# Four-stage layernorm, linear, layernorm sandwich: bf16 weight copies in scratch, and a longer chunk-by-chunk end

**Profiler page.** The page is one execution under the profiler, slowest core; times in us unless marked ns, Lnnn a source line. Parts: engine busy times, 40 slices in busy tenths (PEclk is TensorE's granted clock), DMA queues, the critical chain, the costliest instruction groups (busy, mean ns, idle before and its releaser), DMA issues.

```text
span 2160.9 us, 25525 instructions; the slowest of 8 cores (2135.5 to 2160.9 us)
## 1 busy us (share of the span) xinstructions
PE 1955.0 (90%) x9160; PEld 867.3 (40%) x9160; DVE 997.5 (46%) x1457; ACT 554.5 (26%) x781; POOL 163.4 (8%) x313
## 2 busy tenths in 40 slices
PE   5799999999997987999999898899999999999930
PEld 1144444444443433445443343344544444444410
DVE  2545555521456556631145655652114444511366
ACT  4333332111333334111133333311122111111110
POOL 2011010000000000000000000000000000001100
PEclk8699999999998998999999899899999999999965
DMA  9467765555899897554589899655458999948988
GB/s 157 78 123 133 130 127 89 96 98 93 183 233 245 170 225 191 90 97 79 98 207 236 210 211 229 164 100 102 73 123 203 242 246 241 229 79 141 197 275 285
DMA packets 109278, 352.63 MB, mean 163 GB/s; under 512 B 12384, under 2 KB 12384, under 8 KB 109152
## 3 DMA queue, kind: packets, MB, share of 16 engines
q0 software_dynamic: 44496, 166.38, 48.3%
q1 hardware_dynamic: 64656, 184.61, 26.0%
HBM read 425.03 MB, written 92.27 MB: 239 GB/s over the span
## 4 chain that ended last, share of the span: by engine, by line
PE 62%; DMA 22%; DVE 8%; ACT 3%; issue 3%; SPq 1%; DVEq 0%; POOL 0%; ACTq 0%; POOLq 0%
PE P_ L297 58%; DMA zr_<-zd 15%; DMA xr_<-yd 4%; DVE xr_ L422 3%; ACT sqb_ L600 2%; PE psE_ L297 1%; DMA out<-xr_ 1%; DMA U_<-xT 1%; DVE U_ L442 1%; DVE zr_ L419 1%; DVE U_ L440 1%; DVE zr_ L417 1%; DMA yd<-xr_ 1%; PE P_ L308 1%; SPq L701 1%
## 5 line engine op out<-in xcount | busy, mean ns | idle before, releaser
L297 PE MATMUL P_<-U_,w_ 128*128 128x512 bf16 x8192 | 1839.2, 385 | 67.8 <-ACT sqe_ L588 40.4
L297 PEld LDWEIGHTS P_<-U_,w_ 128*128 128x128 bf16 x8192 | 805.1, 99 | 1085.8 <-issue 151.6
L391 DVE TENSOR_TENSOR accS_<-accS_,zst_ 128x512 f32<-128x512 f32 x186 | 128.5, 691 | 490.4 <-ACT sqe_ L588 489.2
L587 ACT ACTIVATE zst_<-P_,bis 128x512 bf16<-128x512 f32 x192 | 131.2, 683 | 617.4 <-PE P_ L297 442.4
L417 DVE TENSOR_TENSOR zr_<-zr_,mb_ 128x1024 bf16<-128x1024 bf16 x96 | 66.4, 691 | 265.6 <-DMA zr_<-zd 265.1
L588 ACT ACTIVATE sqe_<-P_,bis 128x512 bf16<-128x512 f32 x256 | 174.3, 681 | 0.0
L404 DVE TENSOR_TENSOR accQ_<-accQ_,sqe_ 128x512 f32<-128x512 f32 x248 | 169.8, 685 | 0.0
L624 ACT CAST U_<-xr_ 128x1024 bf16<-128x1024 f32 x64 | 66.9, 1045 | 355.8 <-DVE xr_ L422 355.8
L665 POOL DMA_DIRECT2D w_<-wF x144 | 76.0, 528 | 921.0 <-PE P_ L297 447.2
L587 ACT ACTIVATE U_<-P_,bis 128x512 bf16<-128x512 f32 x64 | 44.0, 687 | 375.1 <-PE P_ L308 328.8
L662 POOL DMA_DIRECT2D w_<-wA x128 | 68.0, 533 | 935.6 <-PE P_ L297 915.5
(11 more groups left out here) (66 smaller groups left out, 418.2 us busy)
## 6 DMA issues: line engine op xcount, KB each, us to landing
w_<-wF POOLq DMA_DIRECT2D x144, 544.0 KB, 8.4
w_<-wA POOLq DMA_DIRECT2D x128, 512.0 KB, 5.6
xr_<-xT SPq DMA_DIRECT2D x64, 512.0 KB, 10.2
yd<-xr_ SPq DMA_DIRECT2D x64, 512.0 KB, 7.7
xr_<-yd SPq DMA_DIRECT2D x64, 512.0 KB, 8.4
out<-xr_ SPq DMA_DIRECT2D x64, 512.0 KB, 6.3
zd<-zst_ SPq DMA_DIRECT2D x96, 256.0 KB, 5.4
zr_<-zd SPq DMA_DIRECT2D x96, 256.0 KB, 11.2
```

The lines of the kernel that those rows point to most:

```text
L297: m = t.matmul(bank[:], wt[:, q * 128:(q + 1) * 128], col(U[c], k), start=(k == 0), stop=(k == KT - 1 and kind != "F"))
L391: held(v.tensor_add(tgt, tgt, src))
L587: a.activation(z, P[n % 4][:], AF.Identity, bias=b)
```

**Starting point.**

| | before |
|---|---|
| time, median of 3 | 2166.72 us |
| the profiled execution: time, span | 2162.45 us, 2160.9 us |
| TensorE matmul busy | 1955.0 us (90%) |
| VectorE, ScalarE busy | 997.5 us (46%), 554.5 us (26%) |
| weight loads to SBUF, first matrix | 128 of 512 KB |
| weight loads to SBUF, second matrix | 144 of 544 KB |
| HBM read, written | 425.03 MB, 92.27 MB |
| chain that ended last | PE 62%, DMA 22%, DVE 8%, ACT 3% |

**Task.**

```python
x = x + layernorm(layernorm(x) @ W.T + b)                 # x: 16384 tokens x 4096, W: 4096 x 4096
h = layernorm(x)
base = h @ W_base.T + b_base                              # W_base: 4096 x 4096
# 8 experts of rank 16, the best two of each token weighted by softmax
lora = einsum("ter,eor,te->to", einsum("td,erd->ter", h, lora_A), lora_B, w) * 2.0
x = x + layernorm(base + lora)
```

**Modification.**

`SKEW` goes from 8 to 12. While the first matrix's blocks 16 to 31 lie in SBUF in stage 0, SyncE writes their bf16 form to a scratch tensor in HBM; stage 1 takes these 16 blocks first and reads them from scratch, and blocks 0 to 15 after them from f32. The second matrix's blocks 20 to 31 are written in stage 2 and read from scratch in stage 3, where each is used, and read, once for chunk 2 and once for chunk 3. A weight buffer is refilled only after its copy is written. `FOLD` is False, so the code under it does not run; `PA`, `FIN_A`, `FIN_B` and `P2A` reproduce the step numbers of before.

```diff
-SKEW = 8
+SKEW = 12
+SCR_A = 16
+SCR_F = 12
+FOLD = False
...
-    stage(1, "A", (2, 3), (0, 1))
+    stage(1, "A", plain[OC - SCR_A:] + plain[:OC - SCR_A], (2, 3), (0, 1))
...
+    wsA = nc.dram_tensor("wsA", [max(SCR_A, 1), 2, 128, 2048], BF16, kind="Internal").ap()
+    wsF = nc.dram_tensor("wsF", [max(SCR_F, 1), 2, 128, 2176], BF16, kind="Internal").ap()
...
+        def kept(i):
+
+            s, ls, kind, oc, chunks = STEPS[i]
+            return s == 0 and oc >= OC - SCR_A or kind == "F" and s == 2 and oc >= OC - SCR_F
...
                     o = j - NW
+                    if o >= 0 and kept(o // 2):
+                        g.wait_ge(w_kept[o % NW], 16 * KEPT_BY[o])
...
+                    elif s == 1 and oc >= OC - SCR_A:
+                        g.dma_start(W[j % NW][:, 0:2048],
+                                    wsA[oc - OC + SCR_A, kh]).then_inc(w_in[j % NW], 16)
+                    elif s == 3 and oc >= OC - SCR_F:
+                        g.dma_start(W[j % NW][:],
+                                    wsF[oc - OC + SCR_F, kh]).then_inc(w_in[j % NW], 16)
...
+            def keep(i):
+                if i >= NSTEP or not kept(i):
+                    return
+                s, ls, kind, oc, chunks = STEPS[i]
+                for kh in range(2):
+                    j = 2 * i + kh
+                    y.wait_ge(w_in[j % NW], 16 * (j // NW + 1))
+                    if kind == "A":
+                        y.dma_start(wsA[oc - OC + SCR_A, kh],
+                                    W[j % NW][:, 0:2048]).then_inc(w_kept[j % NW], 16)
+                    else:
+                        y.dma_start(wsF[oc - OC + SCR_F, kh],
+                                    W[j % NW][:]).then_inc(w_kept[j % NW], 16)
...
                     for ss, c, g in outs(ls):
                         store(ss, c, g)
                         ahead(ss, c, g)
+                keep(i + 1)
```

More of the change, by code:

```diff
@@ L24 @@
 HPOS = 27
-SKEW = 8
+SKEW = 12
+SCR_A = 16
+SCR_F = 12
+FOLD = False
+PA = 8
+FIN_A = PA + 1
+FIN_B = 2 * PA + 2
+P2A = [9, 22, 23, 24]
 NW = 5
@@ L34, in build_steps, with stage @@
     steps = []
-    def stage(s, kind, pair, lora_pair):
+    def stage(s, kind, order, pair, lora_pair):
         ls = 0
-        for oc in range(OC):
-            if lora_pair is not None and oc == HPOS:
+        for oc in order:
+            if lora_pair is not None and ls == HPOS:
                 steps.append((s, ls, "H", 0, lora_pair))
@@ L43, in stage @@
             ls += 1
-    stage(0, "A", (0, 1), None)
-    stage(1, "A", (2, 3), (0, 1))
-    stage(2, "F", (0, 1), (2, 3))
+    plain = list(range(OC))
+    stage(0, "A", plain, (0, 1), None)
+    stage(1, "A", plain[OC - SCR_A:] + plain[:OC - SCR_A], (2, 3), (0, 1))
+    stage(2, "F", plain, (0, 1), (2, 3))
     ls = 0
@@ L60, with build_units @@
 NSTEP = len(STEPS)
[L61 to L67, removed]
+def build_units():
+    units = [[] for _ in STEPS]
+    of, place, n = {}, {}, 0
+    for i, (s, ls, kind, oc, chunks) in enumerate(STEPS):
+        if kind == "H":
+            continue
+        pairs = [(c, oc) for c in chunks]
+        if FOLD and i < 2:
+            pairs = [(i, 0), (i, 1)]
+        for c, o in pairs:
+            k = place.get((kind, c), 0)
+            place[(kind, c)] = k + 1
+            units[i].append((n, c, o, k))
+            of[(kind, c, k)] = n
+            n += 1
+    return units, of
+UNITS, UNIT_OF = build_units()
 UNITS_BY = [sum(len(u) for u in UNITS[:i + 1]) for i in range(NSTEP)]
 H_BY = [sum(1 for st in STEPS[:i + 1] if st[2] == "H") for i in range(NSTEP)]
+FIRST = 2 if FOLD else 0
 BG = {0: (2, 3), 1: (0, 1), 2: (2, 3), 3: (0, 1)}
@@ L122, in build_nc @@
         el = sb("el", [128, 64], F32)
+        wsn = sb("wsn", [128, 2], F32)
         m1 = sb("m1", [128, 8], F32)
@@ L136, in build_nc @@
         w_half = sem("w_half")
+        w_kept = sems("w_kept", NW)
         h_mm = sem("h_mm")
@@ L152, in build_nc @@
         ln_ok = sem("ln_ok")
+        ws_pe = sem("ws_pe")
+        ws_a = sem("ws_a")
+        fix_ok = sem("fix_ok")
         ib_ok = sem("ib_ok")
@@ L203, in pass1 @@
             a, b = BG[s]
[L204 to L207, removed]
+            if 1 <= ls <= PA:
+                return [(a, g) for g in range(NG * (ls - 1) // PA, NG * ls // PA)]
+            if FIN_A < ls < FIN_B:
+                q = ls - FIN_A
+                return [(b, g) for g in range(NG * (q - 1) // PA, NG * q // PA)]
             return []
@@ L211, in pass2 @@
             a, b = BG[s]
[L212 to L217, removed]
+            if ls in P2A:
+                k = P2A.index(ls)
+                return [(a, g) for g in range(NG * k // len(P2A), NG * (k + 1) // len(P2A))]
+            if FIN_B <= ls < FIN_B + 4:
+                return [(b, 4 * (ls - FIN_B) + g) for g in range(4)]
             return []
@@ L238, in build_nc @@
                     LEFT.append((4, c, g))
+        def kept(i):
+            s, ls, kind, oc, chunks = STEPS[i]
+            return s == 0 and oc >= OC - SCR_A or kind == "F" and s == 2 and oc >= OC - SCR_F
+        KEPT_BY = {}
+        for i in range(NSTEP):
+            for j in (2 * i, 2 * i + 1):
+                KEPT_BY[j] = (KEPT_BY.get(j - NW, 0)) + kept(i)
         def tensor_program(t):
@@ L277, in head_stats, with head_raw @@
                     m.then_inc(hd_pe, 1)
+            def head_raw(c):
+                p = c % 2
+                for g in range(NG):
+                    n = SQ[(-1, c, g)]
+                    if g % 2 == 0:
+                        t.wait_ge(ux_in[c][g // 2], 16)
+                    for k in (2 * g, 2 * g + 1):
+                        for o in range(2):
+                            j = 2 * o + k // 16
+                            if c == 0 and k % 16 == 0:
+                                t.wait_ge(w_in[j], 16)
+                            m = t.matmul(P[2 * c + o][:],
+                                         W[j][:, k % 16 * 128:(k % 16 + 1) * 128], col(U[c], k),
+                                         start=(k == 0), stop=(k == KT - 1))
+                            if c == 1 and k == 15:
+                                m.then_inc(w_half, 1)
+                            if k == KT - 1:
+                                m.then_inc(mm_unit, 1)
+                    t.wait_ge(bg_a, n + 1)
+                    for j in range(2):
+                        k = 2 * g + j
+                        t.matmul(psM[p][:], onesb[:], col(U[c], k),
+                                 start=(k == 0), stop=(k == KT - 1))
+                        m = t.matmul(psE[p][:], onesb[:], col(sqb[n % NQ], j),
+                                     start=(k == 0), stop=(k == KT - 1))
+                    m.then_inc(hd_pe, 1)
+                    if c == 1 and g == 5:
+                        t.wait_ge(st_a, 1)
+                        for o in range(2):
+                            for k in range(KT):
+                                m = t.matmul(psM[0][:, o:o + 1],
+                                             W[2 * o + k // 16][:, k % 16 * 128:
+                                                                (k % 16 + 1) * 128],
+                                             onesb[:, 0:1], start=(k == 0), stop=(k == KT - 1))
+                        m.then_inc(ws_pe, 1)
             def half(i, kh, chunk_no):
@@ L290, in half @@
                         t.wait_ge(z_ev, n - 3)
-                if chunk_no == 0 or i == 0:
+                if chunk_no == 0 or i == FIRST:
                     t.wait_ge(w_in[j % NW], 16 * (j // NW + 1))
@@ L294, in half @@
                     k = 16 * kh + q
-                    if i == 0 and k % 2 == 0:
+                    if i == FIRST and k % 2 == 0:
                         t.wait_ge(u_ok, NG * c + k // 2 + 1)
@@ L333, in tensor_program @@
             t.wait_ge(c_v, 3)
-            head_stats(0)
-            for i in range(NSTEP):
-                s, ls, kind, oc, chunks = STEPS[i]
[L337 to L342, removed]
+            if FOLD:
+                head_raw(0)
+                head_raw(1)
+            else:
+                head_stats(0)
+            for i in range(FIRST, NSTEP):
+                s, ls, kind, oc, chunks = STEPS[i]
+                if i == FIRST:
+                    half(i, 0, 0)
+                    half(i, 1, 0)
+                    if not FOLD:
+                        head_stats(1)
+                    half(i, 0, 1)
+                    half(i, 1, 1)
                     continue
@@ L356, in tensor_program @@
                     if kh == 0 and s < 3:
-                        if ls == 9:
+                        if ls == FIN_A:
                             stats(s, "x" if s == 0 else "y", BG[s][0])
-                        if ls == 18:
+                        if ls == FIN_B:
                             stats(s, "x" if s == 0 else "y", BG[s][1])
@@ L391, in accumulate, with unit_sums @@
                     held(v.tensor_add(tgt, tgt, src))
```

(84 more changed lines are left out.)

**Outcome.** Faster: a run takes 2.5% less time than it did.

The changed kernel takes 2112.73 us (median) beside 2166.77 us for the kernel before on the same chip. The ratio is 0.9751, with a 95% interval of 0.9722 to 0.9781: faster. 2118 us was forecast, between 2098 and 2140. In most sets of runs a few executions were disturbed and ran up to some 11% longer; the ratios leave them out, so a median of all runs can stand higher than its ratio says.

A forecast was written before the change was run, and what follows sets the result against it. TensorE was taken to bound most of the kernel, but not where the change acts, where DMA load delays it. Gains of 30 and 20 less 2 made 48 us off 2166.7: 2118 us, between 2098 and 2140.

The forecast's parts named there:

- 30 us of the 37 or so: Stage 1: with cheaper weight loads the background ring keeps its pace, and 30 us of TensorE's roughly 37 us waits come back.
- the place in the stage: Stage 1: weights fall from about 0.5 to 0.25 of the DMA engines in the very 16 steps the background ring runs.
- 20 of 23.9 us: End of kernel: TensorE's 23.9 us wait before chunk 3's last statistics shrinks; 20 us taken as gain.
- four blocks more for chunk 2 and loads of half the price: End: chunk 2 done four blocks earlier, weights under its output cost half, each serving one chunk; together 20 us gained.
- The copies themselves: Scratch writes, some 30 MB, about 90 us of DMA time over 28 steps where DMA has room: 2 us lost.
- the forecast's strongest rival: Copies land late, holding up weight loads a microsecond or so in each of 28 steps: about 2185 us; slower given 0.05.
- Stage 2's own stalls: Stage 2: TensorE's stalls there were expected to stay, with no gain or loss counted.
- The halving itself: Weight loads: a block read as bf16 costs about half the DMA time, from 2.9 against 1.4 thousandths of span per MB.

**Why the prediction was right, and where its terms were off.**

The change gained because a weight block that is read back as bf16 takes about half the DMA engines' time of one that is cast from f32 (a share of 0.51 against 0.93 with the same 153 GB/s landing), in the two places where weight loads and other transfers compete. In stage 1 the background work, which finishes two chunks beside the matmuls, held TensorE up less: 32.8 us less, 520.6 to 487.8. From the start of stage 3 to the end it was 16.2 us less. Together 49 us, and the medians of the runs lie 54 us apart.

Stage 1 was forecast to give 30 us of the 37 or so that TensorE waited there; it gave 32.8. The median over the cores of these waits fell from 33.5 to 11.4 us, so the stage shrank by more than the waits did. Most of the rest, 10.7 us, is in the matmuls: the same number of them was busy 476.6 us instead of 486.5, at a mean granted clock of 0.98 instead of 0.95 (medians of the cores). One place where that time went: in the kernel before, on core 4, a wait of 3.57 us for an evacuation by ScalarE ends at 631.37 us (first line: start, length, engine, [wait <- what ended it]):

```profile
631.37 29.50 PE L297 MATMUL P_<-U_,w_ 128*128 128x512 bf16 x128 [3.57 <-ACT sqe_ L588]
...
630.00:636.00 6.00, 4.63 (x14) 1.83 (x15) 4.18 (x7) 2.24 (x4) 0.00 (x0) 0.72 0.98 188
636.00:642.00 6.00, 6.00 (x30) 2.73 (x28) 3.60 (x5) 2.00 (x2) 0.53 (x1) 1.00 0.81 294
```

14 matmuls in 4.63 busy us right after it (331 ns each) at a mean granted clock of 0.72, then 30 in 6 us (200 ns) at 1.00: for part of the first window the clock stood at its lower level, 1.2 of 2.4 GHz. The Trainium skill, "TensorE: Matmul & The Clock Gate", section "HAM oscillation — how this bites in real kernels", describes a kernel whose matmuls start slow after each of its waits for a DMA; the 0.72 agrees with it, behind a wait for ScalarE. The forecast counted the waits alone and took 30 us of them, where 22.1 came back; that the sum was near is luck, as 9.9 us of faster matmuls, which it had put at nothing, made up for it. That the place in the stage makes the gain, as the forecast had it, was shown by reading the same copies in the last 16 steps instead of the first: stage 1 took 515.2 us. What the new order of the blocks does with f32 reads was not run.

At the end 20 of 23.9 us were forecast and 16.2 came: 20.0 up to chunk 3's last statistics, less 3.7 behind them. The size is near, but the way there was not the forecast's, and part of it is luck. The step that was off is that four blocks more for chunk 2 and loads of half the price add up, so that little of the 23.9 us would be left. TensorE still waits 11.9 us (median of the cores, 24.9 before) for chunk 2's output to let VectorE take chunk 3's last sums, where 3.9 were left to it. Another 5.4 us are waits for the weights themselves in stage 3, which the forecast did not count and which are gone.

Chunk 2's output hardly got faster: its 16 groups took 78.7 us, 81.3 before. Each of the last blocks is read twice, once for each chunk, so the longer stretch also loads more: 18 weight halves fall beside this output instead of 10, and 18 at 0.55 of the price are the DMA time of 9.9. The wait shrank because the output starts four blocks earlier at the old pace, so that TensorE has eleven blocks of its own behind that point instead of seven. Apart, the two halves of the change show it: with the copies but only the last eight blocks chunk by chunk, as before, the 16 groups took 67.0 us and stage 3 with the end gained 12.7 (beside the kernel before on another chip); with twelve blocks chunk by chunk but f32 reads they took 107.8 us, and the whole kernel lost 0.4 to 8.7 us on its chip; and the twelve blocks added 3.5 to 4.8 us to the copies.

The last piece, behind chunk 3's statistics, took 3.7 us longer (66.2 to 69.9), a term that the forecast put at nothing. Two groups of chunk 2 are no longer made there (VectorE is busy 41.1 us instead of 45.8), but VectorE now waits 5.3 us for ScalarE at its start, which these groups had filled, and 16.7 instead of 13.1 us for its loads (medians). Why the loads come later is not shown.

The copies themselves were forecast to cost 2 us, as some 90 us of DMA time in room that stood empty. They cost nothing that shows: with them the DMA share late in stage 0 rose from 0.53 to 0.70 and 0.78, while the stage took 555.8 us (556.5 before) and stage 2, which writes the other copies, 528.5 (527.9). Nothing is seen, then, of the forecast's strongest rival, that late copies hold up the weight loads, about 2185 us; a microsecond in each of 28 steps would by itself make 2195, and the forecast does not say what it took off. Stage 2's own stalls stayed, as forecast: the median of them is 14.7 us for y's statistics and 15.8 us for evacuations before, 13.7 and 16.6 after.

The halving itself was argued from the shares of two queues over the whole span, 2.9 against 1.4 thousandths of the span for each MB. It held in a stretch with weight loads alone, but the same average would not have given it back afterwards: the weight queue's share went from 48.3% only to 47.7%, though 80 of its 280 weight loads (272 before) were now cheap. With the same 280 loads all read as f32 it was 51.4%, and with the same copies read in the last steps of stage 1 it was 44.9%. So the share moves with what stands beside the loads, and was no safe source for a price; that the halving came out is in part luck. The stretch with the loads by themselves, 0.93 of the DMA engines for 57 us, was there in the trace of before.

Whether the price of the casting read lies in the f32 bytes that leave HBM or in the cast at the DMA engines was not tried: the bf16 read takes half the bytes out of HBM and casts nothing, both at once.

**What to carry to other kernels.**

If the same weights are cast from f32 more than once, a bf16 copy written in a stage with idle DMA engines and read in one where they are full is worth up to what the full stage waits, and what its matmuls lose behind the waits; put the cheap reads in the steps with the most other traffic, since the same reads elsewhere gained 7.5 us where these gained 31.1, on one chip. Working one chunk at a time at the end starts its output earlier but reads each weight block once more, so here it paid only with the cheap loads, and little. Take the price of a transfer from a stretch in which it runs alone, not from a queue's share of the whole span.

**What the runs showed that was not expected.**

The longer chunk-by-chunk end changes its sign with the price of the load: 0.4 to 8.7 us lost with f32 reads, 3.5 to 4.8 us gained with bf16 reads. It slowed chunk 2's output by as much as the cheap reads sped it up, 78.7 us for 16 groups beside 81.3. And a wait of TensorE cost about half as much again as its own length in stage 1: waits shrank by 22.1 us (33.5 to 11.4), the matmuls' own time by 9.9, the stage by 32.8 (medians of the cores).
